# A decoder layer: first tokens loaded and normalised tile by tile, zero products ahead, a second sum spread over steps, one product for the output bias, projections in another order

## The chip, the cores and the metric

The kernel runs on one NeuronCore of one Trainium2 chip. The metric is the device time in microseconds (us) of one execution. The runs of the kernel before gave a median of 119.74 us (3 runs, 119.69 to 119.88).

## What is computed

One decoder layer with normalisation behind each sum, for x of 2 batches x 256 tokens x 256 features and a context of 2 x 512 x 256:

```python
# 1: attention-like layer: A sums a cosine similarity of K and V over the tokens
Xn = layernorm(x, gamma, beta); Q, K, V = split(Xn @ W_in + b_in); K, V = rotary(K), rotary(V)
A = 0.5 * sum(cos(K) * cos(V), tokens) + 0.5
x = layernorm(x + (A * Q) @ W_out + b_out + x)
# 2: cross attention, 16 heads of 16 features, 512 keys, scores clipped to +-50
x = layernorm(x + layernorm(rs * (softmax(q k / 4, mask) v @ Wo.T + bo)) * ln_gamma + ln_beta)
# 3: gated feed-forward, 704 inner features
x = layernorm(x + (silu(x @ gate.T * gs) * (x @ up.T * us)) @ down.T * ds)
```

## The kernel before

Everything is written out by hand: each engine has its own list of instructions, and semaphores join them. Tokens lie in tiles of 128, two for each batch (`TT` = 2). PSUM has 8 banks; `plan()` names for each product the bank (or two) that it fills and the order in which TensorE makes them, and `begin` waits until the bank's last user has been copied out.

**Start.** SyncE issues the loads in one list: x of batch 0 (both tiles, 256 KB), the key and value columns of `w_in` (`w_kv`), the bias rows, x of batch 1, the rotary tables, `wk`, the context of batch 0, the query columns of `w_in` (`w_q`) and the rest. ScalarE issues `col` (columns of constants) and `mask_sb`. TensorE makes 20 transposes of the identity (L1010, `WARM_UP`) and then waits for z. VectorE takes mean and variance of both tiles (`moments`: L560, L563, L565), GpSimd raises the variance to the power -0.5 (L315), VectorE writes z (L572), TensorE transposes it (L912), ScalarE and VectorE scale the two feature chunks into `z_t` (L409, L576), and `kv_proj` (L968) makes K and V. Then come `first_k` (keys of batch 0, L938), `feature_proj` (`aq`, the query part, L976), `similarity` (L993), the transposes of batch 1's z, `y_proj` (L983), `kv_proj(1, 0)`, `first_v` (L946), the transposes of x1 (L924, job `x1t`), `q_proj(0, 0)` (L1004), `kv_proj(1, 1)`, and `scores(0, 0)`. ScalarE's list holds in that stretch, among others: `take_q(0, 0)` (L396), `gate_weights(1)` (L425, L426), `square_norms(1, 1)` (L417), and then the first exponential (L497).

**Attention.** Each batch has 16 steps, of 4 heads x 128 keys x 256 tokens. In step s ScalarE takes the exponential of the scores (L497), VectorE clips it (L756) and TensorE weighs the values with it (`weigh`, L1062). Two steps make a unit; `unit(u)` makes the scores of the next unit (L1049), weighs two steps that lie behind, and then makes the jobs of `side_jobs`. `weights` has four buffers. VectorE's list has one `if` for each step that has other work behind its clip: in batch 1 this is the second sum of batch 0, `delta_moments` (s = 6), `delta_centre` (7), `stream2_sum` (8), `stream2_moments` (9), `stream2_normalise` (11), and `turn_pv(1, 0)` (12), which turns the first half of the weighed values. `out_proj(b)` (L1075, L1079) multiplies the heads with `wo`; ahead of each token tile it adds the output bias as two products over one row, one for its high and one for its low part:

```python
for n in range(2):
    nc.tensor.matmul(out_tile, one_row[:], bo_hl[n][:], start=(n == 0), stop=False)
if t == 0:
    pe.wait_ge(heads_ready[b], DC)
```

**Feed-forward.** `inner` makes gate and up products and `down` the second product (all L931); VectorE multiplies (`gated`, L822, L824, L828) and splits off the low part (`hidden_low`, L835, L837, L840), and the first sum of batch 1 is interleaved. Its list there is `gated(0, 1)`, `stream2_moments(1)`, `gated(0, 2)`, `hidden_low(0, 1)`, `stream2_normalise(1)`, `hidden_low(0, 2)`, `x2_low(1)`. The job `x2t` transposes x2 (L924), and `x2_high` (L458) and `x2_low` (L815) split it for `inner`.

## Time and profile before

| | |
|---|---|
| median of 3 runs | 119.74 us |
| the profiled execution | 119.68 us |
| its span, first to last instruction | 117.9 us |
| busy: TensorE, VectorE, ScalarE, GpSimd | 104.7, 86.3, 70.5, 28.1 us |
| mean granted clock of TensorE | 0.992 |
| moved by DMA | 12.22 MB |

The span is the time between the first and the last instruction of the profiled execution; 1.8 us of its time lie around it. PE is TensorE's matmul, PEld its weight load, DVE VectorE, ACT ScalarE, POOL GpSimd, SP SyncE; "L12" is line 12 of the kernel. An fp32 product stands in the profile as two records. Where an instruction's engine was idle ahead of it, the row says how long and what released it. Records of pipelined instructions overlap, so work is best counted from start to start.

### The profile page before, as it was taken

The page shows a single profiled execution, that of the slowest core. Times are in us where ns is not written, and L with a number is a line of the kernel's source. Part 1 is how long each engine was busy: PE and PEld are TensorE (multiplying, and loading weights), DVE is VectorE, ACT ScalarE, POOL GpSimd, SP SyncE. Part 2 cuts the span into 40 slices and gives each one's busy share as a digit, 9 for nine tenths or more (in the row PEclk, how much of TensorE's full clock was granted, in tenths as well). Part 3 has the DMA queues.
Part 4 walks back from the last instruction along what each step waited for, and adds up shares of the span by engine and source line. Part 5 has one row for each costly group of instructions (what it writes and reads, how often), then busy time and mean ns, then how long its engine had stood idle before and what let it go on. Part 6 is the DMA issues. An engine that isn't in the chain of part 4 may idle for free. (4 is left out here: it accounts for less than half of the span.)

```text
span 117.9 us, 2264 instructions
## 1 busy us (share of the span) xinstructions
PE 104.7 (89%) x856; PEld 71.9 (61%) x856; DVE 86.3 (73%) x211; ACT 70.5 (60%) x105; POOL 28.1 (24%) x42
## 2 busy tenths in 40 slices
PE   4969999989899999999989998969999979999930
PEld 4933567474665665566654554323779968999820
DVE  0545996887299999797798809999956885647572
ACT  4013568967998899848989739879441342244200
POOL 7303833850592200520020002130001120200021
PEclk9999999999999999999999999999999999999996
DMA  2999999989346683050019200000000000020002
GB/s 72 306 283 372 372 409 387 304 234 207 66 72 133 133 169 62 0 89 6 0 33 200 39 0 0 0 6 0 0 3 0 6 0 0 0 89 0 6 0 89
DMA packets 7882, 12.22 MB, mean 104 GB/s; under 512 B 832, under 2 KB 5184, under 8 KB 7872
## 3 DMA queue, kind: packets, MB, share of 16 engines
q1 hardware_dynamic: 6304, 8.26, 21.0%
q0 software_dynamic: 1280, 3.80, 17.1%
q8 instruction: 7, 0.11, 0.4%
q10 hardware_dynamic: 288, 0.02, 0.2%
q14 instruction: 3, 0.02, 0.1%
HBM read 7.75 MB, written 0.52 MB: 70 GB/s over the span
## 5 line engine op out<-in xcount | busy, mean ns | idle before, releaser
L497 ACT ACTIVATE weights<-ps,mask_bias 128x1024 f32<-128x1024 f32 x32 | 33.9, 1111 | 6.2 <-PE ps L1049 5.6
L756 DVE TENSOR_SCALAR weights<-weights 128x1024 f32<-128x1024 f32 x32 | 22.5, 712 | 7.8 <-ACT weights L497 7.7
L1062 PE MATMUL ps<-weights,v_sb 128*32 128x256 f32 x256 | 18.0, 387 | 1.5 <-DVE weights L756 1.5
L1062 PEld LDWEIGHTS ps<-weights,v_sb 128*32 128x32 f32 x256 | 6.2, 109 | 11.3 <-issue 5.0
L315 POOL TENSOR_TENSOR rstd<-var_eps,power 128x2 f32<-128x2 f32 x7 | 5.8, 822 | 20.6 <-DVE var_eps L565 20.5
L534 ACT ACTIVATE silu<-ps,col 128x256 f32<-128x256 f32 (+1 forms) x12 | 5.0, 466 | 7.6 <-PE ps L931 7.6
L1049 PE MATMUL ps<-q_high,k_high 32*128 32x512 f32 x64 | 8.1, 492 | 1.5 <-ACT weights L497 1.2
L467 ACT ACTIVATE hidden_high<-silu 128x512 fp32r<-128x512 f32 x6 | 3.8, 631 | 8.0 <-DVE silu L828 5.8
L968 PE MATMUL ps<-w_in_sb,z_t 128*128 128x512 f32 x16 | 7.4, 597 | 0.7 <-DVE z_t L576 0.7
L1049 PEld LDWEIGHTS ps<-q_high,k_high 32*128 32x128 f32 x64 | 3.2, 182 | 7.6 <-issue 7.4
L369 POOL TENSOR_TENSOR rstd<-var_eps,power 128x2 f32<-128x2 f32 x2 | 1.7, 859 | 24.2 <-DVE var_eps L565 24.2
L931 PE MATMUL ps<-x_high,gate_high 128*128 128x256 f32 x24 | 7.1, 296 | 0.4 <-DVE x_low L815 0.2
L931 PE MATMUL ps<-down_high,hidden_high 128*128 128x256 f32 x20 | 6.0, 302 | 0.9 <-DVE hidden_low L840 0.7
L931 PE MATMUL ps<-x_high,gate_low 128*128 128x256 f32 x24 | 6.7, 280 | 0.0
L931 PE MATMUL ps<-x_low,gate_high 128*128 128x256 f32 x24 | 6.7, 280 | 0.0
L325 POOL TENSOR_TENSOR crossed<-kv,sin 128x128 f32<-128x128 f32 x8 | 5.1, 691 | 6.6 <-DVE kv L603 6.6
L1049 PE MATMUL ps<-q_low,k_high 32*128 32x512 f32 x64 | 6.6, 391 | 0.0
L1049 PE MATMUL ps<-q_high,k_low 32*128 32x512 f32 x64 | 6.6, 390 | 0.0
L417 ACT ACTIVATE squares<-kv 128x256 bf16<-128x256 f32 x8 | 3.3, 409 | 4.4 <-DVE kv L603 4.4
L1010 PE MATMUL ps<-ident 128*128 128x128 f32 x20 | 4.5, 420 | 1.6 <-POOL ident L306 1.6
L931 PE MATMUL ps<-down_high,hidden_low 128*128 128x256 f32 x20 | 5.6, 282 | 0.0
L931 PE MATMUL ps<-down_low,hidden_high 128*128 128x256 f32 x20 | 5.6, 281 | 0.0
(148 smaller groups left out, 258.9 us busy)
## 6 DMA issues: line engine op xcount, KB each, us to landing
ctx_sb<-ctx_t SPq DMA_DIRECT2D x2, 512.0 KB, 7.5
gate_sb<-gate_t SPq DMA_DIRECT2D x1, 768.0 KB, 10.0
down_sb<-down_t SPq DMA_DIRECT2D x1, 768.0 KB, 13.8
gate_low<-gate_sb POOLq DMA_DIRECT2D x1, 768.0 KB, 5.8
down_low<-down_sb POOLq DMA_DIRECT2D x1, 768.0 KB, 5.8
row<-rows SPq DMA_DIRECT2D x1, 640.0 KB, 8.6
up_sb<-up_t SPq DMA_DIRECT2D x1, 640.0 KB, 11.2
up_low<-up_sb POOLq DMA_DIRECT2D x1, 640.0 KB, 5.8
```

The lines of the kernel that those rows point to most:

```text
L315: nc.gpsimd.tensor_tensor(rstd[:, b, :], var_eps[:, b, :], power[:, 0:TT], ALU.pow).then_inc(rstd_ready, 1)
L325: last = nc.gpsimd.tensor_tensor(crossed[:, t, :, odd::2], kv[:, t, :, 1 - odd:ROT:2], sin[:, t, odd::2].unsqueeze(1).to_broadcast([P, 2, ...
L417: nc.scalar.activation(squares[:, t, n, :], kv[:, t, n, :], ACT.Square, accum_out=norm_sq[:, b, t, n:n + 1]).then_inc(norms_ready[b], 1)
L467: nc.scalar.activation(hidden_hl[0][:, 2 * m:2 * m + 2], silu[:, n % 2], ACT.Copy).then_inc(hidden_high_ready, 1)
L497: nc.scalar.activation(weights[:, (e - 1) % NE], ps[:, k0:k0 + 2, :].rearrange("p a (h s) -> p (a h) s", h=2), ACT.Exp, scale=SCORE_SCALE, ...
L534: last = nc.scalar.activation(silu[rows, n % 2, i, :], ps[rows, bank("gate", b, m), S * i:S * (i + 1)], ACT.Silu, scale=col[rows, C_GS + f ...
L756: nc.vector.tensor_scalar(w, w, E_HIGH, E_LOW, ALU.min, ALU.max).then_inc(clipped, 1)
L931: last = nc.tensor.matmul(dst, stationary(u, i), moving(w, i), start=(first and n == 0), stop=(end and n == len(terms) - 1))
L968: last = nc.tensor.matmul(ps[:, bank("kv", b, t), :], z_t[:, i, P * n:P * (n + 1)], w_in_sb[:, i, D:3 * D], start=(i == 0), stop=(i == DC ...
L1010: nc.tensor.transpose(ps[:, 7, 0:P], ident[:], ident[:])
L1049: ins = nc.tensor.matmul(ps[:, bank("scores", b, s) + r % 2, :].rearrange("p (h s) -> p h s", h=2), k_hl[u][rows, c, keys], q_hl[v][rows, ...
L1062: last = nc.tensor.matmul(ps[32 * j:32 * (j + 1), bank("pv", b, c), S * half:S * (half + 1)], v_sb[:, b * KT + kt, (2 * c + half) * HG + j ...
```

## The change

It has six parts.

1. Tile 0 of batch 0's x goes in alone as SyncE's first load (128 KB); tile 1 is ScalarE's second load, behind `col` and ahead of `mask_sb`. Moments, the power, z, the transposes and the scaling are done for each tile by itself; VectorE takes the moments of both tiles ahead of the first z. K and V of tile 0 start when one chunk of its `z_t` is there.
2. The 20 transposes of the identity become 11 fp32 products of a tile of zeros (VectorE clears it first of all), and two more behind the first transposes.
3. Of SyncE's loads, the bias rows are cut in two, `w_q` moves ahead of the rotary tables, and x of batch 1 behind the context.
4. TensorE's list up to the first scores has another order, and `first_v(2)` is made ahead of `scores(0, 0)`; ScalarE takes `aq` ahead of the first keys, and VectorE adds the bias of `kv(1, 1)` ahead of `split_q_high(0, 0)`.
5. The output bias is one product over two rows, made from `bo` by two instructions of VectorE (`split_bo`), and each half of the heads is waited for by itself.
6. In batch 1 the second sum of batch 0 starts one step earlier, its moments are cut in two steps, x2 is written in two steps, `turn_pv(1, 0)` moves from step 12 to step 15, and `x2t(0)` has bank 2. In the feed-forward `hidden_low(0, 1)` moves ahead of `gated(0, 2)`.

```diff
-WARM_UP = 20
+WARM_UP = 11
+WARM_ON = 2
...
-    return {1: [(("delta", 0), 7)], 6: [(("x2t", 0), 6)]}.get(w, [])
+    return {1: [(("delta", 0), 7)], 6: [(("x2t", 0), 2)]}.get(w, [])
...
+        one_rows = sb("one_rows", [2, P], F32R)
+        bo_high, bo_parts = (sb(name, [2, D], F32R) for name in ("bo_high", "bo_parts"))
...
+        warm = kv_prod[:, 0, 0, 0:P]
...
-            sp.dma_start(x_sb[:, batch(0, TT)], x_v[:, batch(0, TT)]).then_inc(loaded["x0"], 16)
+            sp.dma_start(x_sb[:, 0], x_v[:, 0]).then_inc(loaded["x0"], 16)
             sp.dma_start(w_in_sb[:, :, D:], by_chunk(w_in)[:, :, D:]).then_inc(loaded["w_kv"], 16)
-            sp.dma_start(row[:, 0:R_BV], rows[:, 0:R_BV].to_broadcast([P, R_BV])).then_inc(loaded["row"], 16)
-            sp.dma_start(x_sb[:, batch(1, TT)], x_v[:, batch(1, TT)]).then_inc(loaded["x1"], 16)
+            sp.dma_start(row[:, 0:R_BOUT], rows[:, 0:R_BOUT].to_broadcast([P, R_BOUT])).then_inc(loaded["row"], 16)
+            sp.dma_start(w_in_sb[:, :, 0:D], by_chunk(w_in)[:, :, 0:D]).then_inc(loaded["w_q"], 16)
             sp.dma_start(cos[:], rope_cos.rearrange("(t p) d -> p t d", p=P)).then_inc(loaded["cos"], 16)
             sp.dma_start(sin[:], rope_sin.rearrange("(t p) d -> p t d", p=P)).then_inc(loaded["sin"], 16)
             sp.dma_start(wk_sb[:], by_chunk(wk_t)).then_inc(loaded["wk"], 16)
             sp.dma_start(ctx_sb[:, :, batch(0, T)], by_chunk(ctx_t)[:, :, batch(0, T)]).then_inc(loaded["ctx0"], 16)
-            sp.dma_start(w_in_sb[:, :, 0:D], by_chunk(w_in)[:, :, 0:D]).then_inc(loaded["w_q"], 16)
+            sp.dma_start(x_sb[:, batch(1, TT)], x_v[:, batch(1, TT)]).then_inc(loaded["x1"], 16)
+            sp.dma_start(row[:, R_BOUT:R_BV], rows[:, R_BOUT:R_BV].to_broadcast([P, D])).then_inc(loaded["out_row"], 16)
...
-            inverse_root(0)
+            for t in range(TT):
+                uses[0] += 1
+                pool.wait_ge(var_ready, uses[0])
+                nc.gpsimd.tensor_tensor(rstd[:, 0, t:t + 1], var_eps[:, 0, t:t + 1], power[:, 0:1],
+                                        ALU.pow).then_inc(rstd_ready, 1)
...
+            act.dma_start(x_sb[:, 1], x.rearrange("(t p) d -> p t d", p=P)[:, 1]).then_inc(loaded["x0_next"], 16)
...
-            z_scale(0)
+            first_z_scale(0)
+            first_z_scale(1)
             square_norms(0, 0)
             square_norms(0, 1)
+            take_aq(0)
             take_k(0, 0)
-            take_aq(0)
             key_weights()
...
+            def first_moments(t):
+                dve.wait_ge(loaded["x0_next" if t else "x0"], 16)
+                link(nc.vector.bn_stats(stats[:, 0, t, :], x_sb[:, t, :]))
+                link(nc.vector.bn_aggr(mean_var[:, 0, t, :], stats[:, 0, t, :]))
+                nc.vector.tensor_scalar(var_eps[:, 0, t:t + 1], mean_var[:, 0, t, 1:2], 1.0, EPS,
+                                        ALU.mult, ALU.add).then_inc(var_ready, 1)
+                roots[0] += 1
+            def first_normalise(t):
+                dve.wait_ge(rstd_ready, t + 1)
+                nc.vector.tensor_scalar(z[:, t, :], x_sb[:, t, :], mean_var[:, 0, t, 0:1], rstd[:, 0, t:t + 1],
+                                        ALU.subtract, ALU.mult).then_inc(z_ready[0], 1)
+            def first_z_scale(t):
+                dve.wait_ge(*filled("zt_first", t, 1))
+                nc.vector.tensor_scalar(z_t[:, 1, P * t:P * (t + 1)], ps[:, bank("zt_first", t, 1), 0:P],
+                                        col[:, C_GAMMA + 1:C_GAMMA + 2], col[:, C_BETA + 1:C_BETA + 2],
+                                        ALU.mult, ALU.add).then_inc(*take("zt_first", t, 1))
...
-            def bo_low():
+            def split_bo():
                 dve.wait_ge(bo_high_ready, 1)
-                nc.vector.tensor_tensor(bo_hl[1][:], row[0:1, R_BO:R_BO + D], bo_hl[0][:],
-                                        ALU.subtract).then_inc(bo_low_ready, 1)
-
-            tokens_in(0)
+                link(nc.vector.tensor_scalar(row[0:2, R_BO:R_BO + D], row[0:2, R_BO:R_BO + D],
+                                             col[0:2, C_PART:C_PART + 1], None, ALU.mult))
+                nc.vector.scalar_tensor_tensor(out=bo_parts[:], in0=bo_high[:], scalar=col[0:2, C_PART + 1:C_PART + 2],
+                                               in1=row[0:2, R_BO:R_BO + D], op0=ALU.mult,
+                                               op1=ALU.add).then_inc(bo_parts_ready, 1)
+
+            nc.vector.memset(warm, 0.0).then_inc(warm_ready, 1)
+            first_moments(0)
+            first_moments(1)
+            first_normalise(0)
+            dve.wait_ge(loaded["col"], 16)
+            first_z_scale(0)
+            first_normalise(1)
+            first_z_scale(1)
...
+            kv_bias(1, 1)
             split_q_high(0, 0)
             split_q_low(0, 0)
-            kv_bias(1, 1)
...
+            def stream2_stats(b, t):
+                nc.vector.bn_stats(stats[:, b, t, :], delta[:, t, :]).then_inc(stats_taken, 1)
+            def stream2_variance(b):
+                dve.wait_ge(stats_taken, TT)
+                for t in range(TT):
+                    last = nc.vector.bn_aggr(mean_var[:, b, t, :], stats[:, b, t, :])
+                link(last)
+                nc.vector.tensor_scalar(var_eps[:, b, :], mean_var[:, b, :, 1], 1.0, EPS,
+                                        ALU.mult, ALU.add).then_inc(var_ready, 1)
+                roots[0] += 1
+                root_of[b] = roots[0]
...
+                    if b == 1 and s == 5:
+                        delta_moments(0)
                     if b == 1 and s == 6:
-                        delta_moments(0)
+                        delta_centre(0)
                     if b == 1 and s == 7:
-                        delta_centre(0)
+                        stream2_sum(0)
                     if b == 1 and s == 8:
-                        stream2_sum(0)
+                        stream2_stats(0, 0)
                     if b == 1 and s == 9:
-                        stream2_moments(0)
-                    if b == 1 and s == 11:
-                        stream2_normalise(0)
-                    if b == 1 and s == 12:
+                        stream2_stats(0, 1)
+                        stream2_variance(0)
+                    if b == 1 and 10 <= s < 10 + TT:
+                        normalise(0, lambda t: delta[:, t, :], lambda t: x2[:, t, :], x2_ready[0], tiles=[s - 10])
+                    if b == 1 and s == STEPS - 1:
                         turn_pv(1, 0)
...
+            hidden_low(0, 1)
             gated(0, 2)
-            hidden_low(0, 1)
...
+            def first_transpose(t):
+                pe.wait_ge(z_ready[0], t + 1)
+                for c in range(DC):
+                    begin("zt_first", t, c)
+                    nc.tensor.transpose(ps[:, bank("zt_first", t, c), 0:P], z[:, t, P * c:P * (c + 1)],
+                                        ident[:]).then_inc(*full("zt_first", t, c))
...
+            pe.wait_ge(warm_ready, 1)
+            for _ in range(WARM_UP):
+                nc.tensor.matmul(ps[:, 3, 0:P], warm, warm, start=True, stop=True)
             pe.wait_ge(ident_ready, 1)
-            for _ in range(WARM_UP):
-                nc.tensor.transpose(ps[:, 7, 0:P], ident[:], ident[:])
-            transpose_z(0)
+            first_transpose(0)
+            for _ in range(WARM_ON):
+                nc.tensor.matmul(ps[:, 3, 0:P], warm, warm, start=True, stop=True)
             pe.wait_ge(loaded["w_kv"], 16)
-            z_transposed(0)
-            kv_proj(0, 0)
+            kv_proj(0, 0, [0])
+            first_transpose(1)
+            kv_proj(0, 0, [1])
             kv_proj(0, 1)
+            pe.wait_ge(loaded["w_q"], 16)
+            feature_proj(("aq", 0), w_in_sb, z_t)
             pe.wait_ge(loaded["wk"], 16)
             pe.wait_ge(loaded["ctx0"], 16)
             first_k(0)
-            pe.wait_ge(loaded["w_q"], 16)
-            feature_proj(("aq", 0), w_in_sb, z_t)
+            first_k(1, [0])
             similarity(0)
-            first_k(1, [0])
             transpose_z(1)
+            first_k(1, [1])
             y_proj(0)
-            first_k(1, [1])
             z_transposed(1)
             kv_proj(1, 0)
             pe.wait_ge(loaded["wv"], 16)
             first_v(0)
+            first_v(1)
             transposes(("x1t", 0), x1, x1_ready[0], 2)
-            first_v(1)
+            kv_proj(1, 1)
             pe.wait_ge(loaded["wq"], 16)
             q_proj(0, 0)
-            kv_proj(1, 1)
+            first_v(2)
...
-                pe.wait_ge(one_row_ready, 1)
-                pe.wait_ge(bo_low_ready, 1)
+                pe.wait_ge(ones_ready, 1)
+                pe.wait_ge(bo_parts_ready, 1)
                 for t in range(TT):
                     out_tile = ps[:, bank("delta", b), D * t:D * (t + 1)]
-                    for n in range(2):
-                        nc.tensor.matmul(out_tile, one_row[:], bo_hl[n][:], start=(n == 0), stop=False)
-                    if t == 0:
-                        pe.wait_ge(heads_ready[b], DC)
+                    nc.tensor.matmul(out_tile, one_rows[:], bo_parts[:], start=True, stop=False)
                     for i in range(DC):
+                        pe.wait_ge(heads_ready[b], i + 1)
...
             scores(0, 0)
-            first_v(2)
```

On TensorE at the start of the program this stood before (`z` normalised tokens, `z_t` their transpose, `w_in_sb` the weights of the first projection, `wk_sb` the key weights, `kv_prod` the products of K and V):

```order
L1010 MATMUL ps<-ident 128x128 x20
L912 MATMUL ps<-ident,z 128x128 x4
L968 MATMUL ps<-w_in_sb,z_t 128x512 x4
L938 MATMUL ps<-ctx_sb,wk_sb 128x512 x2
L976 MATMUL ps<-z_t,w_in_sb 128x256 x4
L993 MATMUL ps<-pair_inv,kv_prod 128x1 x4
L938 MATMUL ps<-ctx_sb,wk_sb 128x512
L912 MATMUL ps<-ident,z 128x128 x4
L983 MATMUL ps<-w_gated,aq_t 128x256 x4
L938 MATMUL ps<-ctx_sb,wk_sb 128x512
```

and this stands there now (`kv_prod` is the tile of zeros in the first and third row):

```order
L1074 MATMUL ps<-kv_prod 128x128 x11
L964 MATMUL ps<-ident,z 128x128 x2
L1078 MATMUL ps<-kv_prod 128x128 x2
L1031 MATMUL ps<-w_in_sb,z_t 128x512
L964 MATMUL ps<-ident,z 128x128 x2
L1031 MATMUL ps<-w_in_sb,z_t 128x512 x3
L1040 MATMUL ps<-z_t,w_in_sb 128x256 x4
L998 MATMUL ps<-ctx_sb,wk_sb 128x512 x3
L1057 MATMUL ps<-pair_inv,kv_prod 128x1 x4
L972 MATMUL ps<-ident,z 128x128 x4
L998 MATMUL ps<-ctx_sb,wk_sb 128x512
L1047 MATMUL ps<-w_gated,aq_t 128x256 x4
```

The query product (`z_t`, `w_in_sb`) moved ahead of the three key products, and the last key product ahead of `w_gated`.

On TensorE ahead of the first scores this stood before:

```order
L968 MATMUL ps<-w_in_sb,z_t 128x512 x2
L946 MATMUL ps<-wv_sb,ctx_sb 128x256 x2
L924 MATMUL ps<-ident,x 128x128 x4
L946 MATMUL ps<-wv_sb,ctx_sb 128x256 x2
L1004 MATMUL ps<-x_t,wq_sb 128x256 x2
L968 MATMUL ps<-w_in_sb,z_t 128x512 x2
L1049 MATMUL ps<-q_high,k_high 128x512 x4
```

and now:

```order
L1031 MATMUL ps<-w_in_sb,z_t 128x512 x2
L1006 MATMUL ps<-wv_sb,ctx_sb 128x256 x4
L984 MATMUL ps<-ident,x 128x128 x4
L1031 MATMUL ps<-w_in_sb,z_t 128x512 x2
L1068 MATMUL ps<-x_t,wq_sb 128x256 x2
L1006 MATMUL ps<-wv_sb,ctx_sb 128x256 x4
L1118 MATMUL ps<-q_high,k_high 128x512 x4
```

`kv_proj(1, 1)` now stands ahead of the query product of the heads (`x_t`, `wq_sb`), and two more value products ahead of the scores.

On VectorE in batch 1's attention (`weights` rows are the clips of the steps) this stands now, from the clip of step 7 on:

```order
L807 TENSOR_SCALAR weights<-weights 128x1024
L782 SCALAR_TENSOR_TENSOR turned<-turned,rstd_rs,x_sb 128x256 x2
L807 TENSOR_SCALAR weights<-weights 128x1024
L787 BN_STATS stats<-turned 128x6
L807 TENSOR_SCALAR weights<-weights 128x1024
L787 BN_STATS stats<-turned 128x6
L791 BN_AGGR mean_var<-stats 128x2 x2
L793 TENSOR_SCALAR var_eps<-mean_var 128x2
L807 TENSOR_SCALAR weights<-weights 128x1024
L588 TENSOR_SCALAR x2b<-turned,mean_var,rstd 128x256
L807 TENSOR_SCALAR weights<-weights 128x1024
L588 TENSOR_SCALAR x2b<-turned,mean_var,rstd 128x256
```

Behind it come the clips of steps 12 to 15, then the transpose of the weighed values, then `x2_low(0)`; before, that transpose stood behind the clip of step 12.

## Rows read from the trace of the kernel before

**Rows 1.** The page, busy time by engine and the granted clock in 40 slices.

```profile
PE 104.7 (89%) x856; PEld 71.9 (61%) x856; DVE 86.3 (73%) x211; ACT 70.5 (60%) x105; POOL 28.1 (24%) x42
...
PEclk9999999999999999999999999999999999999996
```

**Rows 2.** Timeline, the start: start us, us, engine, line, out<-in, [idle before <-releaser].

```profile
1.55 4.53 PE L1010 MATMUL ps<-ident 128*128 128x128 f32 x20 [1.55 <-POOL ident L306]
...
3.92 0.75 DVE L560 BATCH_NORM_STATS2 stats<-x_sb 128x6 f32<-128x256 f32 x2 [3.92 <-DMA x_sb<-x]
...
4.99 0.17 DVE L565 TENSOR_SCALAR var_eps<-mean_var 128x2 f32<-128x2 f32 x1
...
6.06 0.73 DVE L572 TENSOR_SCALAR z<-x_sb,mean_var,rstd 128x256 f32<-128x256 f32 x2 [0.22 <-POOL rstd L315]
...
6.53 0.76 PE L912 MATMUL ps<-ident,z 128*128 128x128 f32 x4 [0.45 <-DVE z L572]
...
8.02 3.67 PE L968 MATMUL ps<-w_in_sb,z_t 128*128 128x512 f32 x8 [0.73 <-DVE z_t L576]
```

**Rows 3.** Groups by line: busy us, mean ns of one, then idle before.

```profile
L1010 PE MATMUL ps<-ident 128*128 128x128 f32 x20 | 4.5, 420 | 1.6 <-POOL ident L306 1.6
...
L912 PE MATMUL ps<-ident,z 128*128 128x128 f32 x8 | 1.4, 293 | 0.4 <-DVE z L572 0.4
```

**Rows 4.** DMA: the issue of the mask; then KB each and us to landing.

```profile
1.20 0.49 ACTq L386 DMA_DIRECT2D mask_sb<-mask_cols  x1
...
cos<-rope_cos SPq DMA_DIRECT2D x1, 128.0 KB, 6.6
...
mask_sb<-mask_cols ACTq DMA_DIRECT2D x1, 4.0 KB, 4.2
```

**Rows 5.** Timeline, TensorE from the context product to the second scores.

```profile
12.04 1.96 PE L938 MATMUL ps<-ctx_sb,wk_sb 128*128 128x512 f32 x4 [0.35 <-DMA ctx_sb<-ctx_t]
...
19.86 1.02 PE L938 MATMUL ps<-ctx_sb,wk_sb 128*128 128x512 f32 x2
...
23.92 0.63 PE L924 MATMUL ps<-ident,x 128*128 128x128 f32 x4 [0.45 <-DVE x L572]
...
32.19 0.51 PE L1049 MATMUL ps<-q_high,k_high 32*128 32x512 f32 x4 [0.34 <-ACT weights L497]
```

**Rows 6.** Timeline, ScalarE: the first query copy to the first exponential.

```profile
26.46 0.47 ACT L396 ACTIVATE q_sb<-ps,col 128x256 f32<-128x256 f32 x1 [0.43 <-PE ps L1004]
...
29.14 0.42 ACT L417 ACTIVATE squares<-kv 128x256 bf16<-128x256 f32 x1 [0.74 <-DVE kv L603]
...
29.95 2.10 ACT L497 ACTIVATE weights<-ps,mask_bias 128x1024 f32<-128x1024 f32 x2
```

**Rows 7.** Timeline, the output projection: ScalarE of batch 0, TensorE of batch 1.

```profile
69.76 6.60 ACT L497 ACTIVATE weights<-ps,mask_bias 128x1024 f32<-128x1024 f32 x6 [2.83 <-PE ps L1049]
...
86.53 0.38 PE L1075 MATMUL ps<-bo_high,one_row 1*128 1x256 f32 x1
...
86.75 0.28 PE L1075 MATMUL ps<-bo_low,one_row 1*128 1x256 f32 x1
...
86.95 1.13 PE L1079 MATMUL ps<-wo_sb,ctx_out_t 128*128 128x256 f32 x4
```

**Rows 8.** Timeline, second half of batch 1's attention: VectorE and ScalarE.

```profile
71.52 0.75 DVE L560 BATCH_NORM_STATS2 stats<-ps 128x6 f32<-128x256 f32 x2
...
79.81 2.12 ACT L497 ACTIVATE weights<-ps,mask_bias 128x1024 f32<-128x1024 f32 x2 [1.04 <-PE ps L1049]
...
80.11 0.71 DVE L714 STREAM_TRANSPOSE pv_turned<-ps 128x512 f32<-128x512 f32 x1
...
82.57 0.68 DVE L815 TENSOR_TENSOR x_low<-ps,x_high 128x512 fp32r<-128x512 f32 x1
```

**Rows 9.** Timeline, feed-forward of batch 0: VectorE and TensorE.

```profile
95.16 0.42 DVE L822 TENSOR_TENSOR silu<-ps,silu 128x256 f32<-128x256 f32 x1 [0.34 <-ACT silu L534]
...
96.69 0.39 PE L931 MATMUL ps<-down_high,hidden_high 128*128 128x256 f32 x1 [0.74 <-DVE hidden_low L840]
```

48 lines of the change are left out of this document (29 added, 19 removed), and 7 rows, old and new, of the table jobs.

## The prediction

> **What bounds the kernel now.** I read the page first: TensorE is busy for 104.7 of 117.9 us, far ahead of VectorE's 86.3 [rows 1], so time is to be had only where TensorE stands still, does work that nobody needs, or is held by another engine's chain. The timeline then shows four such places. At the start TensorE does nothing useful until 8.02 [rows 2]. Around the first scores it waits for ScalarE's exponentials (0.34 at 32.19) [rows 5]. In batch 1's attention ScalarE sets the pace (6 exponentials in 6.60 us), except that it stands for 2.83 us while TensorE makes the output projection [rows 7] and for 1.04 us at 79.81, when TensorE's next scores stand behind a product that waited for a clip [rows 8]. In the feed-forward TensorE waits 0.74 us for `hidden_low(0, 1)` [rows 9]. Between 32 and 60 us TensorE works nearly without a gap, and the change leaves its work there as it is: a shift at 32 is carried through.
>
> The sum is made against the profiled execution's own 119.68 us (span 117.9 and 1.8 around it), 0.06 below the median of 119.74. A measurement of this kernel can tell about 0.2%, or 0.24 us, from no change.
>
> **The start.** Call L the landing of x's tile 1 and S the start of the first K and V product, 8.02 before. Moments of two tiles took from 3.92 to 5.16; with one set of statistics less (half of 0.75) a tile takes 0.87. z of a tile takes 0.4 [rows 2]. From the first transposes to the product it was 1.49 (6.53 to 8.02); with two transposes in place of four and 128 columns scaled in place of 256 I take 0.9, an estimate from the same rows. VectorE's list has the moments of tile 1 ahead of z of tile 0, so S = L + 0.87 + 0.4 + 0.9 = L + 2.2, and tile 0's early landing alone buys nothing.
>
> No row shows a load of that size from ScalarE's queue. From below, L is 3.9, when both tiles had landed as one load [rows 2]. From above I take 7.8: the rotary table, also 128 KB, took 6.6 us from its issue [rows 4], counted from 1.20. The nearest row is the mask: it was issued at 1.20 as ScalarE's second load, the very place that tile 1 gets, and took 4.2 us for its 4 KB, so it landed at 5.4. Those 4 KB did not overtake what SyncE had queued. With 128 KB less ahead on SyncE's queue I take L = 5.2 and S = 7.4. By the Trainium skill ("DMA: Bandwidth & Descriptors", section "Issuing engines are not separate DMA queues") loads of several issuing engines interleave on the same 16 DMA engines; by that rule tile 1 would share the engines evenly and come well ahead of 5, and the sum would be rival 1's; the mask's row speaks against it.
>
> From S on, TensorE's list runs: four fp32 products of 512 columns at 0.86 (8 records in 3.67) and two transposes, 3.7 [rows 2]. The stretch 12.04 to 19.86 [rows 5] holds the keys, `aq`, the similarity, half a key product, the transposes and `y_proj`, 7.8; the last key product, two records or 0.86, now also stands ahead of `y_proj`. So `y_proj` ends at S + 12.4. From there to `x1t` it was 4.06 (19.86 to 23.92, where TensorE waited for VectorE's x) [rows 5]: S + 16.4; `kv(1, 0)` and two value products lie beside it. From `x1t` to ScalarE's copy of the query it was 2.54 (23.92 to 26.46); `kv_proj(1, 1)`, 1.7, is now inside and `first_v(1)`, 0.9, is out: 3.4. From the copy to the first exponential it was 3.49 [rows 6], of which 0.74 was the wait for `kv(1, 1)`'s bias, which now comes early: 2.75. The first exponential starts at S + 22.6 = 30.0, against 29.95: **the start term is 0.0**. What is won at S is given back because the query product moved behind `kv_proj(1, 1)` while ScalarE's list is as long as ever. The 0.35 us wait for the context at 12.04 goes, since the query product fills it. `first_v(2)` moved ahead of the scores costs nothing: it fills the time in which the query is split, and TensorE will instead stand over 1 us ahead of the second scores, which need both first exponentials. Each 0.1 us of L moves the end by 0.1, down to a floor: 11 products of two records at 0.23 each [rows 2] from about 0.9 end near 5.9, so S is at least 6.8.
>
> The power in single columns on GpSimd, the cut bias rows and x of batch 1 behind the context cost nothing as long as their users come later: VectorE wants batch 1's x near S + 5.5 = 12.9, and the context ahead of it landed at 12.04 with 128 KB more in front. If it is late, `similarity` is next.
>
> **The output bias.** From the high to the low product it was 0.22, from the low one to the first `wo` product 0.20 [rows 7]. One of the two goes, for two tiles in two batches. I take 0.21 each; from below it is nothing, if the two gaps are the price of switching operand types and not of the columns (rival 5); from above 0.24. Batch 0: ScalarE stood all through that projection, so its exponentials start 0.42 sooner. Batch 1: TensorE's own time, **0.42**. Together **0.84**. `split_bo` is one more small instruction of VectorE in step 12 of batch 0, beside TensorE's work.
>
> **The second sum.** ScalarE's ten last exponentials ran from 69.76 to 81.93, with the 1.04 stop; at 1.10 each they take 11.0 and end at 80.8. Behind them stand the last clip (0.64: 81.93 to 82.57) and now `turn_pv(1, 0)`, 0.7, which moved right ahead of `x2_low(0)` [rows 8]: 82.1 against 82.57. VectorE must keep up. It worked without a stop from 71.52 to 82.57; 1.24 of that, the moments, now lie where it idled behind step 5, and up to 0.7 comes in new, as z of step 10 stands one clip, not two, behind its variance and waits for GpSimd: 82.0. Both give **0.5**. Bounds: 0 if the backlog stays, 1.1 if neither were in the way.
>
> **The feed-forward.** The moments ended at 94.8 (0.34 of idle ahead of 95.16). `hidden_low(0, 1)` can now end near 95.5, ahead of TensorE, which stood from 95.95 to 96.69 [rows 9]. The delayed `gated(0, 2)` makes `hidden_low(0, 2)` come at about 97.9, as TensorE gets there: 0 to 0.3 given back. I take **0.7**.
>
> Sum: 119.68 - 0.0 - 0.84 - 0.5 - 0.7 = 117.6.
>
> **Rivals.**
> 1. *Tile 1 lands early* (L at most 4.6). For it: both tiles had landed at 3.9. Against it: the mask. S = 6.8, the first exponential at 29.4, 0.6 more won: 117.0.
> 2. *VectorE's backlog stays in batch 1*, and the term of 0.5 is nil. For it: it is as full as before and `turn_pv` is at the worst place; against it: the idle 2.83 us behind step 5 takes the moments. 118.1.
> 3. *Tile 1 lands late*, like the rotary table, and VectorE, in order, holds back z of tile 0 too, though it has long been there. L = 7.8, S = 10.0, the first exponential at 32.6: 2.6 lost against 2.0 won, 120.3, slower. It decides from L = 7.4 on. For it: 128 KB on a crowded set of queues; against it: the mask.
> 4. *The zeros do not wake TensorE.* 
> 5. *The bias product costs a switch, not its columns*: the 0.84 is nil, 118.5.
>
> **Chances.** Forecast 0.54; rivals 1 to 5: 0.18, 0.10, 0.08, 0.05, 0.05. The forecast's own range, 117.1 to 118.2, comes from L within 0.3 and the bounds of the terms. Rivals 1, 2 and 5 with the same spread reach 116.4 and 118.8; what lies outside is rivals 3 and 4 and tails. Slower is rival 3; within 0.2% is half of rival 4 and a little of rival 3's edge: faster 0.87, same 0.05, slower 0.08.
>
> **What would show it.** In the profile after: VectorE's second statistics at 5.2 and the first K and V product at 7.4, its records 0.43 apart; the first exponential at 30.0 and a wait of over 1 us ahead of the second scores; one bias product and some 0.4 us less for each projection; ten exponentials of batch 1 without the stop of 1.04; the wait for `hidden_low(0, 1)` gone. A first exponential more than 0.4 away from 30.0, or a stop of ScalarE behind step 9, makes the prediction wrong.

## The result, and the profile after

| | before | after |
|---|---|---|
| median of 4 runs each, one chip | 119.81 us (119.69 to 119.95) | 119.25 us (119.15 to 119.5) |
| ratio | | 0.9956, 95% interval 0.9936 to 0.9976 |
| span of the profiled execution | 117.9 us | 117.3 us |

The change makes the kernel faster, by 0.44%; the forecast was 1.8%. The time of 119.25 lies above the range. Three of the four terms came out within some 0.3 us of their size, and the first, the start, cost 1.41 us where it was set at nothing. The sum also carried the 1.8 us around the span over unchanged; after the change they are 2.0 to 2.2 (119.5 - 117.3 in the profiled execution).

The page of the profile after, busy time by engine:

```profile
PE 104.6 (89%) x858; PEld 72.9 (62%) x858; DVE 87.6 (75%) x215; ACT 70.9 (60%) x106; POOL 28.9 (25%) x43
```

TensorE is busy as long as before (104.7 in [rows 1]), so the time must come from its waits. The timeline after, the start on VectorE and TensorE (start us, us, engine, line, out<-in, idle before and what ended it):

```profile
5.40 0.43 DVE L597 BATCH_NORM_STATS2 stats<-x_sb 128x6 f32<-128x256 f32 x1 [1.70 <-DMA x_sb<-x]
...
6.70 0.41 PE L964 MATMUL ps<-ident,z 128*128 128x128 f32 x2 [0.84 <-DVE z L604]
...
7.71 1.10 PE L1031 MATMUL ps<-w_in_sb,z_t 128*128 128x512 f32 x2
```

Tile 1's statistics start at 5.40 (L was put at 5.2) and the first K and V product at 7.71 (7.4). The gain at the start is 0.3 of the 0.6 hoped for. The timeline after, TensorE from `kv_proj(1, 0)` to the second scores, to be held against [rows 5]:

```profile
19.92 1.88 PE L1031 MATMUL ps<-w_in_sb,z_t 128*128 128x512 f32 x4
21.63 1.89 PE L1006 MATMUL ps<-wv_sb,ctx_sb 128*128 128x256 f32 x8
23.80 0.63 PE L984 MATMUL ps<-ident,x 128*128 128x128 f32 x4 [0.28 <-DVE x L588]
25.76 1.98 PE L1031 MATMUL ps<-w_in_sb,z_t 128*128 128x512 f32 x4 [1.33 <-DVE v_sb L666]
27.58 1.03 PE L1068 MATMUL ps<-x_t,wq_sb 128*128 128x256 f32 x4
...
33.62 0.51 PE L1118 MATMUL ps<-q_high,k_high 32*128 32x512 f32 x4 [1.31 <-ACT weights L513]
```

The fourth row is the surprise. `kv_proj(1, 1)` has all its inputs (z of batch 1 and `w_in` have served `kv_proj(1, 0)` at 19.92), yet TensorE stands for 1.33 us ahead of it, and the releaser is `v_sb`, which the product does not read. It is the last user of the product's PSUM bank. `plan()` gives `kv(1, 1)` bank 7, where `v(0, 0)` lay, and `begin` waits for VectorE's copy of `v(0, 0)`. It did so in the kernel before too, where the product started at 26.26 and the copies at 25.41, so that nothing was left to wait for. VectorE's list at that time:

```profile
22.92 0.74 DVE L588 TENSOR_SCALAR x<-x2b,mean_var,rstd 128x256 f32<-128x256 f32 x2 [0.18 <-POOL rstd L320]
23.56 0.75 DVE L683 SCALAR_TENSOR_TENSOR k_low<-ps,col,k_high 128x512 fp32r<-128x512 f32 x1
24.23 0.69 DVE L635 TENSOR_TENSOR kv<-ps,row 128x512 f32<-128x512 f32 x1
24.95 0.42 DVE L639 TENSOR_TENSOR turned<-kv,cos 128x256 f32<-128x256 f32 x1
25.29 0.75 DVE L666 TENSOR_TENSOR v_sb<-ps,row 128x256 f32<-128x256 f32 x2
```

The first of the two copies at 25.29 releases the bank near 25.7. The product was moved ahead of the query product; the copy was left where it was, with three other operations (`k_low`, `kv`, `turned`) between x and it. ScalarE after, from the query copy on:

```profile
28.65 0.47 ACT L406 ACTIVATE q_sb<-ps,col 128x256 f32<-128x256 f32 x1 [2.73 <-PE ps L1068]
...
31.36 2.12 ACT L513 ACTIVATE weights<-ps,mask_bias 128x1024 f32<-128x1024 f32 x2
...
61.59 6.65 ACT L513 ACTIVATE weights<-ps,mask_bias 128x1024 f32<-128x1024 f32 x6 [0.47 <-PE ps L1118]
...
70.77 11.12 ACT L513 ACTIVATE weights<-ps,mask_bias 128x1024 f32<-128x1024 f32 x10 [2.53 <-PE ps L1118]
```

The first exponential comes at 31.36 against 29.95 [rows 6]: 1.41 late. The later groups show how this is won back. Batch 1's first exponential, 60.29 before, is 1.30 late. The group behind the output projection, 69.76 before [rows 7], is 1.01 late: the projection gave 0.29. And all ten exponentials stand in one row: the stop of 1.04 [rows 8] is gone. The end of attention and the feed-forward, VectorE and TensorE:

```profile
81.92 0.69 DVE L807 TENSOR_SCALAR weights<-weights 128x1024 f32<-128x1024 f32 x1 [0.19 <-ACT weights L513]
82.53 0.71 DVE L754 STREAM_TRANSPOSE pv_turned<-ps 128x512 f32<-128x512 f32 x1
83.16 0.65 DVE L869 TENSOR_TENSOR x_low<-ps,x_high 128x512 fp32r<-128x512 f32 x1
...
84.07 0.36 PE L991 MATMUL ps<-x_high,gate_high 128*128 128x256 f32 x1 [0.76 <-DVE x_low L869]
...
87.09 0.38 PE L1143 MATMUL ps<-bo_parts,one_rows 2*128 2x256 f32 x1
...
99.68 0.38 PE L991 MATMUL ps<-x_high,gate_high 128*128 128x256 f32 x1
```

`x2_low(0)` is 0.59 late (83.16 against 82.57 [rows 8]), so the second sum gave 1.01 - 0.59 = 0.42. The projection of batch 1 gave 0.24: it starts 0.56 late (87.09 against 86.53 [rows 7]), and the gate product behind it 0.32 late. The first gate product of batch 1's own feed-forward at 99.68 stood at 100.24 before, so the feed-forward gave 0.32 + 0.56 = 0.88, and TensorE's wait of [rows 9] has no row any more. In sum + 1.30 - 0.29 - 0.42 - 0.24 - 0.88 = - 0.53, beside 0.6 between the spans.

### The profile page after: what moved, and what is told of

Read it like the earlier page. It is cut to its first block and busy times, and to the rows that moved or that the text cites. A ratio compares the mean times of both kernels' runs of the same rounds, so it can differ in the third digit from the quotient of the medians.

```text
span 117.3 us, 2279 instructions
## 1 busy us (share of the span) xinstructions
PE 104.6 (89%) x858; PEld 72.9 (62%) x858; DVE 87.6 (75%) x215; ACT 70.9 (60%) x106; POOL 28.9 (25%) x43
## 5 line engine op out<-in xcount | busy, mean ns | idle before, releaser
L320 POOL TENSOR_TENSOR rstd<-var_eps,power 128x2 f32<-128x2 f32 x6 | 5.3, 888 | 19.4 <-DVE var_eps L581 14.6
L378 POOL TENSOR_TENSOR rstd<-var_eps,power 128x2 f32<-128x2 f32 x2 | 1.4, 706 | 21.8 <-DVE var_eps L581 21.8
L1074 PE MATMUL ps<-kv_prod 128*128 128x128 f32 x22 | 4.8, 413 | 1.0 <-DVE kv_prod L717 1.0
L991 PE MATMUL ps<-x_high,up_low 128*128 128x256 f32 x20 | 5.6, 281 | 0.0
```

The lines of the kernel that those rows point to most:

```text
L320: nc.gpsimd.tensor_tensor(rstd[:, b, :], var_eps[:, b, :], power[:, 0:TT], ALU.pow).then_inc(rstd_ready, 1)
L378: link(nc.gpsimd.tensor_tensor(rstd[:, b, :], var_eps[:, b, :], power[:, 0:TT], ALU.pow))
L991: last = nc.tensor.matmul(dst, stationary(u, i), moving(w, i), start=(first and n == 0), stop=(end and n == len(terms) - 1))
L1074: nc.tensor.matmul(ps[:, 3, 0:P], warm, warm, start=True, stop=True)
```

## Experiments

Each kernel was timed beside the kernel before on its own chip, so ratios are compared, and stretches of the profiled executions where parts of a microsecond matter. The kernel before took 119.4 to 121.3 us on these chips, against 119.7 to 120.0 beside the change, so a difference between the change's ratio and one of these can be half a microsecond off; spans and stretches are the better guide. The theory behind most of them: the PSUM bank, and nothing else in the new start, costs the 1.4 us.

**a1, another bank for `kv(1, 1)`.** Bank 0 was `y_proj`'s and is long free.

```diff
-(("kv", 1, 1), [7])
+(("kv", 1, 1), [0])
```

> The changed kernel with kv(1, 1) in PSUM bank 0 in place of bank 7. Theory A (the missed wait): kv(1, 1) stood 1.33 us because bank 7 still held v(0, 0), which VectorE copies out only behind its key and value work; bank 0 was emptied near 20.8. The wait goes, the query copy comes at 27.3 in place of 28.65, the first exponential at 30.0 in place of 31.36, and the time falls by 1.3 us, to about 118.0. Theory B (VectorE itself is late, the bank is beside the point): the first exponential stays within 0.3 of 31.4 and the time within 0.3 of 119.25.

Measured: 117.81 us, ratio 0.9781 (0.9738 to 0.9825), span 115.9. TensorE and ScalarE:

```profile
24.20 1.88 PE L1031 MATMUL ps<-w_in_sb,z_t 128*128 128x512 f32 x4
25.92 1.03 PE L1068 MATMUL ps<-x_t,wq_sb 128*128 128x256 f32 x4
...
29.68 2.12 ACT L513 ACTIVATE weights<-ps,mask_bias 128x1024 f32<-128x1024 f32 x2
```

One number in a table is worth 1.4 us by the spans (117.3 to 115.9), and 1.50 by the start of batch 1's first exponential (61.59 to 60.09); the wait of 1.33 has no row any more. The first product starts at 7.64 and the first exponential at 29.68, 22.04 later; the prediction had 22.6 for that way.

**a2, the order of before up to the second scores**, banks included, with VectorE's bias of `kv(1, 1)` behind the query split again, and everything else as in the change.

```diff
...
             first_v(0)
-            first_v(1)
             transposes(("x1t", 0), x1, x1_ready[0], 2)
-            kv_proj(1, 1)
+            first_v(1)
             pe.wait_ge(loaded["wq"], 16)
             q_proj(0, 0)
-            first_v(2)
+            kv_proj(1, 1)
...
             scores(0, 0)
+            first_v(2)
             q_proj(0, 1)
```

> The changed kernel with the order of before between the first value product and the second scores on TensorE (kv(1, 1) behind q(0, 0), first_v(2) behind the first scores) and kv(1, 1)'s bias behind the query split on VectorE. Theory A (the new order is what costs): the first exponential at 29.8, where the kernel before had 29.95, and 117.7 us. Theory B (the new order is neutral and the time was lost in the later parts): 119.2 us.

Measured: 117.80 us, ratio 0.9786 (0.9741 to 0.9831), span 115.8, the first exponential at 29.54. The kernel a1 and this one are the same within their intervals. So the new order had nothing to win there, and with another bank it would have lost nothing; the order of before meets bank 7 later, when it is free.

**a3, `hidden_low(0, 1)` back behind `gated(0, 2)`.**

```diff
-            hidden_low(0, 1)
             gated(0, 2)
+            hidden_low(0, 1)
```

> The changed kernel with hidden_low(0, 1) behind gated(0, 2) again. The profiles say that this move alone is worth 0.9 us (the start of the first gate product of batch 1 moved by 0.88 against that of the second gate product of batch 0). If so: 120.1 us, and TensorE waits 0.7 for hidden_low(0, 1). If the gain came from something else, under 0.3 us slower.

Measured: 120.09 us, ratio 0.9982 (0.9953 to 1.0011), span 118.3 against 117.3 with the change whole (117.7 to 118.4 in all executions, against 117.1 to 117.3). The waits are back on TensorE:

```profile
97.11 0.38 PE L991 MATMUL ps<-down_high,hidden_high 128*128 128x256 f32 x1 [0.76 <-DVE hidden_low L894]
...
100.67 0.39 PE L991 MATMUL ps<-x_high,gate_high 128*128 128x256 f32 x1 [0.23 <-DVE x_low L869]
```

From the gate product at 89.64 to the one at 100.67 it is 11.03; with the change 10.13 (89.55 to 99.68). The move is worth 0.90: the wait for `hidden_low` and most of a second one, for `x2_low(1)`, which stands behind it in VectorE's list.

**b1, the kernel before with the one bias product alone** (`split_bo` and its constants come with it).

```diff
...
-                    for n in range(2):
-                        nc.tensor.matmul(out_tile, one_row[:], bo_hl[n][:], start=(n == 0), stop=False)
-                    if t == 0:
-                        pe.wait_ge(heads_ready[b], DC)
+                    nc.tensor.matmul(out_tile, one_rows[:], bo_parts[:], start=True, stop=False)
                     for i in range(DC):
+                        pe.wait_ge(heads_ready[b], i + 1)
```

> The kernel before with only the output bias as one product over two rows. By the prediction 0.21 for each of four tiles, 0.84 us in all: 119.0. By the profiles of before and after (the projections became shorter by 0.29 and 0.24): 0.53 us, 119.3. By the rival that the switch costs and not the product: no change.

Measured: 119.76 us against 120.16, ratio 0.9967 (0.9934 to 1.0), span 117.7 against 117.9. Less than the 0.84 again. From the bias product to the scores behind the projection:

```profile
66.01 0.38 PE L1077 MATMUL ps<-bo_parts,one_rows 2*128 2x256 f32 x1
66.31 1.13 PE L1080 MATMUL ps<-wo_sb,ctx_out_t 128*128 128x256 f32 x4
67.38 0.38 PE L1077 MATMUL ps<-bo_parts,one_rows 2*128 2x256 f32 x1
67.69 1.13 PE L1080 MATMUL ps<-wo_sb,ctx_out_t 128*128 128x256 f32 x4
68.75 0.51 PE L1052 MATMUL ps<-q_high,k_high 32*128 32x512 f32 x4
```

2.74 from 66.01 to 68.75. In the kernel before it was 3.04 (65.72 to 68.76). In batch 1, up to the gate product behind it, it is 2.46 (86.54 to 89.00) against 2.70 (86.53 to 89.23).

**a12, no bias product at all**, to price the one that is left (one execution; a1 with the product left out, so the output lacks its bias).

```diff
-                    nc.tensor.matmul(out_tile, one_rows[:], bo_parts[:], start=True, stop=False)
...
-                        last = nc.tensor.matmul(out_tile, ctx_out_t[:, i, P * t:P * (t + 1)], wo_sb[:, i, :], start=False,
+                        last = nc.tensor.matmul(out_tile, ctx_out_t[:, i, P * t:P * (t + 1)], wo_sb[:, i, :], start=(i == 0),
```

> The kernel with kv(1,1) in bank 0, and without the output bias product (the output bias is left out of the result; four products fewer). Theory A (a bias product costs its own 0.21 us and the rest of its 0.31 is the change to the fp32 product behind it, which stays): each projection of two tiles is 0.3 to 0.5 us shorter, the first wo product starts about 0.1 us behind the product ahead of it later than a product of the same kind would. Theory B (the 0.31 is all the bias product's, so that leaving it out gives 0.62 for each projection): span 1.1 to 1.3 shorter.

Measured: 116.41 us, span 114.3.

```profile
65.67 2.05 PE L1145 MATMUL ps<-wo_sb,ctx_out_t 128*128 128x256 f32 x8
67.65 0.51 PE L1118 MATMUL ps<-q_high,k_high 32*128 32x512 f32 x4
```

1.98 for the projection of batch 0. So for each of its two tiles a pair of bias products cost (3.04 - 1.98) / 2 = 0.53, a single one (2.74 - 1.98) / 2 = 0.38, and the second of a pair only 0.15. In batch 1, up to the gate product, the stretch is 2.70 with the pair, 2.46 with one and 1.54 (85.00 to 86.54) with none: 0.58, 0.46 and 0.12 for each tile. Theory B is the nearer and still too low: the product left out gave 0.76 and 0.92 us where it had 0.62 for each projection, 1.68 together, beside 1.6 between the spans. So in this place the first bias product carries most of the price, and the second, the one that the change removed, little. Rival 5 of the prediction went too far in setting it at nothing: 0.53 of the 0.84 came.

**a11, the second sum of batch 1 as before** (its steps, the turn at step 12, bank 6 for `x2t`), on a1.

```diff
-                    if b == 1 and s == 5:
+                    if b == 1 and s == 6:
                         delta_moments(0)
...
-                    if b == 1 and s == STEPS - 1:
+                    if b == 1 and s == 12:
                         turn_pv(1, 0)
```

> The kernel with kv(1,1) in bank 0, and with batch 1's second sum, the turn of the first values and bank 6 for x2t as in the kernel before. Theory A (the new schedule of the second sum is worth the 0.42 that the two profiles showed between the tenth exponential's group and x2_low): span 0.3 to 0.6 longer than the 115.9 with bank 0 alone, the stop of ScalarE near step 9 is back with 0.9 to 1.1 us, time 118.1 to 118.4. Theory B (removing the stop is paid back in full by the turn behind the last clip): 117.8 within 0.2.

Measured: 118.10 us, ratio 0.9828 (0.9762 to 0.9893), span 116.1. ScalarE:

```profile
68.97 6.61 ACT L513 ACTIVATE weights<-ps,mask_bias 128x1024 f32<-128x1024 f32 x6 [2.52 <-PE ps L1115]
75.86 2.12 ACT L513 ACTIVATE weights<-ps,mask_bias 128x1024 f32<-128x1024 f32 x2 [0.28 <-PE ps L1115]
79.03 2.12 ACT L513 ACTIVATE weights<-ps,mask_bias 128x1024 f32<-128x1024 f32 x2 [1.05 <-PE ps L1115]
```

The stop is back. From the first of these exponentials to the first gate product it is 13.77 (82.74 - 68.97), in a1 13.30 (82.58 - 69.28): 0.47 for the schedule. The span shows 0.2, since this execution reached batch 1's attention 0.3 sooner, and the intervals of the two ratios overlap; the 0.47 rests on the stretch.

**a4, the turn behind `x2_low(0)`**, on a1.

```diff
...
-                    if b == 1 and s == STEPS - 1:
-                        turn_pv(1, 0)
...
             x2_low(0)
+            turn_pv(1, 0)
             normalise_heads(1, 0)
```

> The kernel with kv(1,1) in bank 0, and the turning of the first half of batch 1's values put behind x2_low(0) on VectorE. Theory A (in the second sum x2_low(0) stands behind a turn of 0.6 us that nobody waits for yet, so the second sum gives 0.5 less than it could): x2_low(0) starts 0.6 us earlier, the first gate product too, and the time falls by 0.3 to 0.5 us from 117.8, to about 117.4, because the output projection of batch 1 then waits up to 0.3 us for its heads. Theory B (VectorE has no slack in this stretch, so that the turn is merely paid later): 117.8 within 0.2.

Measured: 117.40 us, ratio 0.9783 (0.9723 to 0.9844), span 114.9. VectorE and TensorE:

```profile
80.65 0.69 DVE L867 TENSOR_TENSOR x_low<-ps,x_high 128x512 fp32r<-128x512 f32 x1
...
81.59 0.36 PE L990 MATMUL ps<-x_high,gate_high 128*128 128x256 f32 x1 [0.16 <-issue]
```

`x_low` now stands right behind the last clip (80.04), and TensorE no longer waits for it. From the first exponential to this gate product it is 52.15 (81.59 - 29.44), in a1 52.90 (82.58 - 29.68); of the 0.75, 0.6 is the turn. TensorE reaches the projection 0.99 sooner than in a1 and finds its heads there. The prediction called the turn's place the worst one, and behind `x2_low(0)` it is indeed 0.6 better. The gain in the span is less sure than in the stretch: a4's executions have 114.9 to 115.8, those of a1 115.2 to 116.0.

**a5, tile 1 as SyncE's second load**, on a1.

```diff
...
             sp.dma_start(x_sb[:, 0], x_v[:, 0]).then_inc(loaded["x0"], 16)
+            sp.dma_start(x_sb[:, 1], x_v[:, 1]).then_inc(loaded["x0_next"], 16)
...
-            act.dma_start(x_sb[:, 1], x.rearrange("(t p) d -> p t d", p=P)[:, 1]).then_inc(loaded["x0_next"], 16)
```

> The kernel with kv(1,1) in bank 0, and tile 1 of x loaded by SP right behind tile 0 instead of by ScalarE's queue. Theory A (5.4 us for tile 1's landing is its queue's start and the work ahead of it, not the 128 KB): tile 1 lands by 4.0 us, its statistics start there, the first K/V product starts at 6.6 to 7.0 instead of 7.64, behind the zero products, and the first exponential and the end come 0.6 to 0.9 us earlier, 117.0 to 117.2. Theory B (transfers share what the memory gives at the start, so the tile lands as late as before, and w_in behind it later still): first product at 7.6 or later, time 117.8 or more.

Measured: 117.42 us, ratio 0.9765 (0.9708 to 0.9821), span 115.4.

```profile
3.72 0.42 DVE L597 BATCH_NORM_STATS2 stats<-x_sb 128x6 f32<-128x256 f32 x1
...
7.02 1.10 PE L1031 MATMUL ps<-w_in_sb,z_t 128*128 128x512 f32 x2
...
29.06 2.12 ACT L513 ACTIVATE weights<-ps,mask_bias 128x1024 f32<-128x1024 f32 x2
```

The tile's load was issued at 1.15, as ScalarE's was in the change (1.16), and it is there at 3.72 without a wait instead of 5.40. Two things differ: the queue, and what goes beside it. `w_in` (512 KB) was issued beside ScalarE's load at 1.15, and behind SyncE's at 1.63. No run tells the two apart. The first product starts 0.62 sooner, the first exponential 0.62, batch 1's first exponential 0.44 (59.65 against 60.09). Now the zero products set the start: they end at 5.9, and z had been there since 4.95.

**a6, the two squares behind the first exponentials**, on a1.

```diff
...
             gate_weights(1)
-            square_norms(1, 1)
...
                     if b == 0 and s == 1:
+                        square_norms(1, 1)
                         up_weights(0)
```

> The kernel with kv(1,1) in bank 0, and ScalarE's two squares of the second half of batch 1 moved from ahead of the first two exponentials to behind them. Theory A (the first exponential is held by ScalarE's own queue, by the squares ahead of it): it starts at 28.8 to 29.0 instead of 29.68, and the time falls by 0.5 to 0.8 us, to 117.0 to 117.3. Theory B (the exponentials are followed by a wait anyway, since the scores behind them come late): the first starts earlier, the third does not, and the time is 117.8 within 0.2.

Measured: 118.61 us, ratio 0.9863 (0.9806 to 0.9919), span 116.4. The intervals of its ratio and a1's just overlap, but its executions (116.4 to 116.6) are all above a1's (115.2 to 116.0), so it is slower.

```profile
29.72 2.12 ACT L512 ACTIVATE weights<-ps,mask_bias 128x1024 f32<-128x1024 f32 x2 [0.76 <-PE ps L1118]
...
33.78 0.47 ACT L406 ACTIVATE q_sb<-ps,col 128x256 f32<-128x256 f32 x1
```

Neither theory holds. The first exponential does not come sooner: with ScalarE free it waits for the scores, which TensorE ends at the same time. The squares filled a gap, and behind it they push the second query copy from 32.94 to 33.78. Two chains meet at the first exponential within 0.1 us: ScalarE's list and TensorE's.

**a7, no zero products**, on a1.

```diff
-WARM_UP = 11
-WARM_ON = 2
+WARM_UP = 0
+WARM_ON = 0
```

> The kernel with kv(1,1) in bank 0 and no zero products at all. Theory A (the zero products bring TensorE to its upper clock level ahead of the first K/V product): the granted clock of the first slices behind 7.6 us is at the lower level, the first K/V products take twice as long each, and the first exponential comes 1.5 to 2.5 us later, time 119.3 to 120.3. Theory B (the zeros do nothing for the stretch that matters, since TensorE waits for its inputs there anyway): the first exponential is within 0.4 us of 29.7, time 117.8 within 0.4.

Measured: 121.07 us, ratio 1.0077 (1.004 to 1.0114), span 119.0: 3.1 us longer than a1, slower than the kernel before.

```profile
7.69 2.04 PE L1031 MATMUL ps<-w_in_sb,z_t 128*128 128x512 f32 x2 [0.49 <-ACT z_t L419]
...
9.96 3.80 PE L1031 MATMUL ps<-w_in_sb,z_t 128*128 128x512 f32 x6
13.60 1.89 PE L1040 MATMUL ps<-z_t,w_in_sb 128*128 128x256 f32 x8
...
33.04 2.12 ACT L513 ACTIVATE weights<-ps,mask_bias 128x1024 f32<-128x1024 f32 x2 [1.10 <-PE ps L1118]
```

The first pair of records takes 2.04 where a1 and the change have 1.10, the next six 3.80 against 2.74; by their lengths they begin at 1.2 GHz, and the level has risen to 2.4 when the query product starts at 13.60, which lasts 1.89 as everywhere. The start to that product is 5.91, in a1 3.73 (7.64 to 11.37): 2.2 us for the clock. The granted clock reads 1.00 throughout this stretch, so here only the lengths tell. The zeros do wake TensorE, and rival 4 is out (its price, 2 us, was right). By the Trainium skill ("TensorE: Matmul & The Clock Gate", "What's actually happening") what a monitor sees is how busy the engine was; that products of nothing but zeros count too was the prediction's own reading, and this run bears it out.

The first exponential is 3.36 late (33.04 against 29.68), so another 1.1 us come later; 0.88 of them is a wait for VectorE's `q_low` (last section).

**a9, the three edits a1, a4 and a5 together.**

> The changed kernel with three edits at once: kv(1,1) in bank 0, the turn of batch 1's first values behind x2_low(0), and tile 1 of x loaded by SyncE. Theory A (the gains lie in different stretches and add up): span 114.8 to 114.3 against the 115.9 of the kernel with bank 0 alone (0.6 from the turn, 0.6 from the tile, less up to 0.3 lost at the end), time 116.4 to 116.9. Theory B (VectorE's list takes back what an earlier start gives): 117.2 to 117.6.

Measured: 117.09 us, ratio 0.9762 (0.9701 to 0.9822), span 115.0. The first exponential comes at 29.05, as with a5, and the gate product at 81.72, no sooner than with a4 (81.59). What a5 gives is lost on the way. ScalarE's third pair of exponentials starts at 35.94 against 36.33 in a4, the fourth at 40.54 against 40.71, the seventh at 52.48 against 52.36. In between stand VectorE and GpSimd:

```profile
31.93 0.87 POOL L351 DMA_DIRECT2D x_sb<-x  x1 [6.38 <-DMA x_sb<-rows]
...
33.92 0.69 DVE L647 TENSOR_TENSOR turned<-turned,crossed 128x512 f32<-128x512 f32 x1 [1.68 <-POOL crossed L335]
```

GpSimd's list has an addition to x1 ahead of the cross products of `kv(1, 1)` (`crossed`, its part of the rotation), and the addition waits for a load of bias rows. That load landed later than in a4 (10.3 us from its issue, 9.1 in a4), GpSimd went on at 31.93 against 30.72, and VectorE, which waits for the cross products 1.68 us here (1.46 in a5, not at all in a4), comes to the clip at 35.66 against 35.52. The sixteen records of the weighing behind that clip take 1.28 from 35.84 on (1.07 in a4), and at 50.90 TensorE waits 0.32 for `pv_turned`. So a start 0.4 us sooner than a4's ran into a load that did not come sooner, and the gains do not add: theory B for the tile, theory A for the bank and the turn.

**a10, nine zero products in place of eleven**, on a9.

> The three edits, and nine zero products ahead instead of eleven. Theory A (with tile 1 early, the zero products themselves hold back the first transposes, whose z is there 0.8 us earlier): the transposes start at 5.1 to 5.3 instead of 5.9, and the first K/V product at 6.2 to 6.6 with records still 0.43 apart; time 0.3 to 0.7 below the kernel with eleven. Theory B (fewer zeros leave TensorE at the lower level when the products start): the first products' records stand 0.86 apart, as without zeros, and the time is 1 to 2.5 us above. Theory C (w_in is what the product waits for): product at 6.9 or later, no difference within 0.2.

Measured: 117.23 us, ratio 0.9769 (0.971 to 0.9828), span 115.1.

```profile
5.09 0.66 PE L963 MATMUL ps<-ident,z 128*128 128x128 f32 x2
6.43 1.20 PE L1030 MATMUL ps<-w_in_sb,z_t 128*128 128x512 f32 x2
...
12.34 2.81 PE L997 MATMUL ps<-ctx_sb,wk_sb 128*128 128x512 f32 x6 [0.19 <-DMA ctx_sb<-ctx_t]
...
12.96 0.75 DVE L576 BATCH_NORM_STATS2 stats<-x_sb 128x6 f32<-128x256 f32 x2 [0.69 <-DMA x_sb<-x]
```

The products start at 6.43, 0.59 sooner, and nearly at full length. Then two loads have not landed. TensorE waits 0.19 for the context, and VectorE 0.69 for batch 1's x. The second is what counts: the second half of `kv_prod` stands behind those statistics in VectorE's list and comes at 14.84 (14.55 in a9), `similarity` starts at 15.36 (15.09), and the first exponential at 29.33, 0.28 later than with eleven. The start is right by theory A, the time is nobody's. The prediction had this bound beside the path and told its mechanism: "If it is late, `similarity` is next."

No kernel was clearly better than a1: a4, a5 and a9 have 0.9783, 0.9765 and 0.9762 beside 0.9781, within one another's intervals. By the medians of their spans (115.8, 115.4, 115.1, 115.0) the turn gives some 0.4 us on top, the tile 0.7 and both 0.8. All are faster than both the kernel before and the change.

## Why the prediction was wrong, by its steps

**The start, 0.0: wrong, and the cause of the miss.** S was put 0.3 low (7.4 for 7.71), of which 0.2 is L. The sum from S to `x1t` was 0.4 too long: 12.4 to the end of `y_proj` (12.2 measured), 16.4 to `x1t` (16.1). That the two errors cancel is luck. The step that failed is "From `x1t` to ScalarE's copy of the query it was 2.54 (23.92 to 26.46); `kv_proj(1, 1)`, 1.7, is now inside and `first_v(1)`, 0.9, is out: 3.4". It was 4.85 (23.80 to 28.65). It counted TensorE's work and not what a moved product waits for: not its inputs, which were there, but its PSUM bank. The wait of 1.33 is in the trace, and a1 removes it with one number. Both facts were at hand: the bank in `plan()`, and the place of the copy in VectorE's list. No rival held this mechanism; L = 5.40 leaves rivals 1 and 3 out. The step behind it, 2.75 from the copy to the first exponential, measured 2.71, and the wait of 1.31 ahead of the second scores was as told. With the bank free the same working, from the S that came, gives 7.64 + 22.6 = 30.2, against 29.68 in a1, so its other steps were 0.5 too long in all.

"A first exponential more than 0.4 away from 30.0" was to make the prediction wrong: it was 1.36 away.

**Where tile 1 lands.** 5.40 for 5.2; the mask's row was the right one to read. The mechanism given for it is only half tested: a5 shows that 128 KB issued at the same moment have landed by 3.7 from SyncE's queue with `w_in` behind them, and at 5.4 from ScalarE's with `w_in` issued beside them. By the Trainium skill ("DMA: Bandwidth & Descriptors", "Issuing engines are not separate DMA queues") the two loads interleave on the same engines. An even share was the prediction's reading of it, and 5.4 speaks against that: the small load got no early end. No run here shows the interleaving itself.

**The output bias, 0.84: too large.** 0.29 in batch 0 and 0.24 in batch 1, 0.53 together. The spacing of start times, 0.21, is not what a product costs when it goes: the pair cost 0.53 for each tile and a single one still costs 0.38 in batch 0, 0.58 and 0.46 in batch 1 (b1 and a12).

**The second sum, 0.5: right**, with 0.42 in the trace and 0.47 by a11. VectorE kept up: it idled 0.19 ahead of the last clip and 0.59 ahead of x2. Rival 2 is out.

**The feed-forward, 0.7: right in its place, 0.2 too small.** 0.88 in the trace, 0.90 by a3. Nothing was given back, and `x2_low(1)`'s wait of 0.23 went too.

Sum of what the terms missed by: start 1.30 (as it reached batch 1), bias 0.31, second sum 0.08, feed-forward - 0.18, together 1.5, as between the spans (115.8 forecast, 117.3 measured). The rest is a term that the sum took over from the run of before without a reason, the 1.8 around the span. It is 1.8 in b1 too, and 2.0 to 2.2 in nearly every execution of the change and of all kernels built on it. So some 0.25 us of the miss lie outside the span: 117.6 + 1.5 + 0.25 = 119.35, beside 119.25. What makes them is open; it is neither the bias product (b1) nor the zeros (a7).

"A shift at 32 is carried through" was nearly so for the late start (1.41 became 1.30), and not for an early one (0.62 became 0.44 in a5, nothing was left in a9, where GpSimd's load came in between).

## What to carry to other kernels

When a product is moved forward on TensorE, look up its output bank's last user and find that user's copy-out in the copying engine's list: an order is only as good as the slot that it writes to, and the releaser in the wait's row (`v_sb`, which the product does not read) names that slot at once. Price an instruction that goes by the stretch around it, with and without it, where its type differs from its neighbours'. And where two chains end within 0.1 us of each other, as here at the first exponential, taking work from one of them gives nothing.
